# Four graph layers on eight cores: every engine's queue, the loads and the PSUM banks in another order

### What is the reference?

```python
h = relu(layernorm(x)); x = x + L0(h, adj)      # attention, then k = 0..2 hops:
    e = leaky_relu(sj[:, None, :] + si[:, :, None] + ab)
    transition = adj * exp(e) / (sum(adj * exp(e), -1) + 1e-12)
    H = sum_k (transition^k @ h) @ Wk[k] + bk[k]; return relu(H)
h = relu(layernorm(x)); x = x + L1(h, adj)      # Wh = h @ W; softmax over axis 1 of leaky_relu(Wh1 + Wh2^T)
    h_prime = attention @ Wh; return elu(h_prime)
h = relu(layernorm(x)); x = x + L2(h, adj)      # three times adj @ (x @ W) + b, relu between
h = relu(layernorm(x)); x = x + L3(h, nodemask, adj, adj)
    q, k, v = heads(h @ W_qkv)                  # 8 heads of 64
    attn = softmax(masked(q @ k^T * scale)) * 0.33 + 0.33 * adj + 0.33 * exp(-adj)
    return (attn @ v) @ W_out + b_out
```

### Which lines change?

All lists are put in another order: the loads and stores, GpSimd's, ScalarE's, VectorE's and TensorE's steps, and the PSUM bank of every tile, with the waits that follow from them. The idle matmuls get banks of their own and stand singly, each a step of the list; there are 22 in place of 23. The wait for the first two small loads is split in two, one semaphore each. The instructions inside a step stay as they are. TensorE's list below is cut to its beginning; it goes on in the same way for all 8 pairs.

```diff
-    WARM_UP = 13
+    WARM_UP = 12
         BANK = {
-            "T_h0": (2, 5, 2, 5, 3, 6, 4, 3),
+            "T_h0": (1, 4, 2, 3, 1, 3, 4, 3),
...
-            "warm": (0,),
+            "warm": (0, 1, 2, 2, 2, 3, 3, 3, 0, 4, 1),
...
             load_bias_rows()
+            load_weight("w1")
+            load_x(3)
+            load_w1_t()
+            load_adj(1)
             load_weight("k0")
-            load_x(3)
-            load_adj(1)
-            load_w1_t()
-            load_weight("w1")
+            load_adj_t(1)
+            load_weight("wq")
+            load_weight("wout")
             load_weight("g1")
...
-            def keep_clock(count):
+            def keep_clock(i, count, /, **after):
+                free(after)
+                if i == 1:
+                    pe.wait_ge(sem["const_set"], 1)
                 for _ in range(count):
-                    mm(bank("warm", 1), warm[:, 0:P], warm[:, :])
+                    mm(bank("warm", i), warm[:, 0:P], warm[:, :])
...
             def attention0(**after):
                 free(after)
-                pe.wait_ge(sem["att_in"], 32)
+                pe.wait_ge(sem["cols_in"], 16)
+                pe.wait_ge(sem["wv_t_in"], 16)
...
-            pe.wait_ge(sem["const_set"], 1)
-            keep_clock(WARM_UP)
-            pe.wait_ge(sem["const_set"], 3)
-            keep_clock(3)
+            keep_clock(1, WARM_UP)
             attention_constant()
-            keep_clock(1)
+            keep_clock(2, 1)
+            f_transpose0(1)
+            keep_clock(3, 1)
+            keep_clock(4, 1)
+            keep_clock(5, 1)
             attention0()
-            keep_clock(1)
-            f_transpose0(1)
-            keep_clock(3)
-            f_hop2_hi(1, att0=1)
+            keep_clock(6, 1)
+            keep_clock(7, 1)
+            keep_clock(8, 1)
+            f_hop2_hi(1)
             f_hop2_lo(1)
-            biases(c0=1)
-            keep_clock(1)
+            biases()
             f_logits0(1)
+            f_hop1(1)
             f_transpose0(2)
-            f_hop1(1, sup2=1)
-            attention1(bias_rows=1)
-            f_trans_T(1, trans=1)
+            attention1()
+            f_trans_T(1)
+            f_hop2_hi(2)
+            f_transpose0(3, trans_T=1)
+            f_agg1(1)
             f_hop0(1, bias_rows=1)
-            f_agg1(1)
-            f_hop2_hi(2, sup2=1, h0_lo=2)
             f_agg0(1)
             f_hop2_lo(2)
-            f_transpose0(3, h0_lo=1)
-            keep_clock(1)
-            f_logits0(2, sup2=2)
-            f_hop0(2, trans_T=1)
-            f_hop1(2, x1=1)
-            f_trans_T(2, att1_cols=1)
-            f_hop2_hi(3, agg1=1)
+            f_hop2_hi(3, att1_cols=1)
+            f_logits0(2)
+            f_hop1(2)
+            keep_clock(9, 1, x1=1)
+            f_hop0(2)
+            f_trans_T(2)
+            keep_clock(10, 1)
+            keep_clock(11, 1)
+            f_transpose1(1)
...
```

More of the change, by code:

```diff
@@ L423, in _ @@
             power(1, 2)
+            masks(1)
             power(2, 1)
+            power(0, 5)
+            x2_bias(1)
             power(1, 3)
-            power(0, 5)
+            power(0, 6)
+            power(1, 4)
             distance(1)
-            power(0, 6)
-            x2_bias(1)
-            power(1, 4)
+            power(2, 2)
+            power(3, 1)
+            power(0, 7)
+            bias(1)
+            power(1, 5)
             x2_bias(2)
-            power(2, 2)
-            masks(1)
@@ L463, in _ @@
             distance(5)
+            x2_bias(6)
+            power(3, 5)
             masks(5)
-            x2_bias(6)
+            power(2, 7)
+            masks(6)
             bias(5)
-            x3_bias(4)
+            power(1, 8)
             distance(6)
-            masks(6)
-            power(3, 5)
-            power(1, 8)
+            x3_bias(5)
+            masks(7)
             bias(6)
+            power(3, 6)
             x2_bias(7)
-            power(2, 7)
-            x3_bias(5)
+            power(2, 8)
@@ L737, in _ @@
             s_sup_b(1)
-            f_trans_T(5)
+            f_elu(2)
+            f_agg1(5)
+            f_h1(4)
             f_exp1(3)
-            f_h0(6)
-            f_agg1(5)
-            high_part("wout", D)
+            f_apply2(2)
+            f_wh(4)
+            f_zt(2)
             f_neg(3)
-            f_wh(4)
+            s_h3(1)
+            f_sup2(6)
+            relu_hi(1, 2)
+            f_logits1(4)
+            relu(1, 2)
             f_elu(3)
-            f_apply2(2)
-            f_sup2(6)
@@ L748, in _ @@
             f_row_logit(6)
[L749 to L750 removed]
+            s_k_01(1)
+            f_exp1(4)
             f_exp0(6)
[L752 to L753 removed]
+            f_exp_adj(2)
+            s_sup_a(2)
             s_q(1)
[L755 to L771, removed]
             relu_hi(2, 2)
             relu(2, 2)
+            f_neg(4)
+            f_trans_T(6)
+            s_exps(0, 1)
+            f_h0(7)
+            f_elu(4)
+            s_sup_b(2)
+            f_apply2(3)
+            s_exps(2, 1)
+            f_sup2(7)
+            f_agg1(6)
+            s_exps(1, 1)
+            f_zt(3)
+            s_exps(3, 1)
+            f_h1(5)
@@ L774, in _ @@
+            relu_hi(1, 3)
+            f_row_logit(7)
+            relu(1, 3)
+            s_v(1)
+            f_apply2(4)
+            s_h3(2)
+            f_wh(5)
+            f_exp0(7)
             s_sup_a(3)
[L775 to L778, removed]
+            f_zt(4)
+            f_logits1(5)
+            s_k_01(2)
+            s_q(2)
             relu_hi(2, 3)
+            f_trans_T(7)
             relu_hi(1, 4)
+            f_exp1(5)
@@ L801, in _ @@
[L801 to L810, removed]
+            s_exps(1, 2)
+            s_ot(0, 1)
+            s_exps(2, 2)
+            f_exp_adj(3)
+            s_sup_b(3)
+            f_h1(6)
+            f_neg(5)
+            f_elu(5)
+            s_exps(0, 2)
+            s_exps(3, 2)
+            s_sup_a(4)
@@ L811, in _ @@
             f_agg1(7)
             f_wh(6)
+            f_apply2(5)
+            s_v(2)
+            s_h3(3)
+            f_h0(8)
+            f_logits1(6)
+            f_zt(5)
+            f_exp1(6)
+            relu_hi(1, 5)
+            s_k_01(3)
+            s_q(3)
+            relu(1, 5)
+            relu_hi(2, 4)
+            f_neg(6)
+            relu(2, 4)
+            s_ot(0, 2)
+            f_elu(6)
+            s_ot(1, 2)
+            s_exps(1, 3)
+            s_exps(2, 3)
+            s_exps(0, 3)
@@ L832, in _ @@
+            s_exps(3, 3)
+            f_sup2(8)
+            f_row_logit(8)
             s_v(3)
-            relu(1, 5)
             f_zt(6)
-            f_h0(8)
+            f_wh(7)
             s_h3(4)
-            f_wh(7)
-            f_sup2(8)
             relu_hi(1, 6)
-            s_sup_a(5)
             relu(1, 6)
+            f_logits1(7)
+            s_q(4)
+            s_k_01(4)
+            f_exp0(8)
+            s_ot(1, 3)
             relu_hi(2, 5)
+            s_ot(0, 3)
             relu(2, 5)
-            f_row_logit(8)
+            f_exp1(7)
@@ L878, in _ @@
             s_exps(3, 5)
             f_zt(7)
+            f_h1(8)
             s_exps(1, 5)
+            s_sup_b(6)
+            relu_hi(1, 7)
+            s_exps(2, 5)
+            relu(1, 7)
             s_v(5)
+            s_h3(6)
             f_wh(8)
-            s_h3(6)
             f_logits1(8)
-            relu_hi(1, 7)
-            relu(1, 7)
             f_exp1(8)
+            f_neg(8)
+            s_sup_a(7)
+            f_elu(8)
             s_k_01(6)
-            f_neg(8)
-            f_elu(8)
@@ L1253, in _ @@
             f_stats2(2)
+            f_h1_lo(4)
             f_att1(3)
-            f_h0_lo(6)
-            f_wh_logits(4)
+            norm_shift(2, 2)
             s_x3(1)
             s_stats3(1)
-            norm_shift(2, 2)
-            f_pos(3)
-            s_apply3(1)
+            f_wh_logits(4)
+            s_apply3(1)
+            f_zt_lo(2)
+            f_hops(5)
+            f_cap(4)
+            s_h3_lo(1)
+            f_x1(5)
+            f_pos(3)
+            f_stats0(7)
+            f_maxima1(4)
@@ L1305, in _ @@
+            s_apply3(2)
+            s_rsum(2, 1)
+            s_probs(2, 1)
+            f_wh_logits(5)
+            s_rsum(3, 1)
+            s_rsum(1, 1)
+            y_lo(1, 3)
+            f_x1(6)
+            s_probs(1, 1)
+            s_h3_lo(2)
+            f_transition(7)
             s_probs(0, 1)
             s_at(2, 1)
-            s_apply3(2)
-            s_rsum(1, 1)
-            y_lo(2, 3)
-            f_apply1(6)
-            s_probs(1, 1)
-            s_rsum(3, 1)
-            s_at(0, 1)
@@ L1314, in _ @@
-            s_h3_lo(2)
+            s_at(1, 1)
+            f_zt_lo(4)
+            f_stats1(6)
+            s_probs(3, 1)
             f_cap(5)
-            s_probs(3, 1)
-            f_transition(7)
-            f_h1_lo(6)
             f_apply0(8)
             s_k_23(2)
```

(351 more changed lines are left out.)

862 lines of the change are left out of this document (296 added, 566 removed), and 40 rows, old and new, of the table BANK.

### What did one profiled run look like?

One profiled execution on the slowest core, in us unless ns is written; L12 is line 12 of the kernel. 1 busy time (PEld: TensorE's weight loads), 2 busy tenths in 40 slices (PEclk: granted clock), 3 DMA queues, 4 the chain that ended last, 5 costly groups with the idle time before them and its releaser, 6 DMA issues.

```text
span 298.1 us, 7304 instructions; the slowest of 8 cores (296.3 to 298.1 us)
## 1 busy us (share of the span) xinstructions
PE 291.0 (98%) x2433; PEld 269.8 (91%) x2433; DVE 244.1 (82%) x905; ACT 193.0 (65%) x630; POOL 72.5 (24%) x98
## 2 busy tenths in 40 slices
PE   8999899999999999999999999999999999999995
PEld 3698799999999999989999999999999999989895
DVE  2699899999989998898998626898997868648994
ACT  1546865789757884794659662955865785428671
POOL 2101112324461043023413041613120334400001
PEclk9999999999999999999999999999999999999999
DMA  5955451200010000020000000100000001100002
GB/s 138 287 160 146 62 166 35 56 18 20 0 40 0 2 18 3 4 70 2 18 3 36 2 0 2 54 2 0 8 31 2 0 2 38 36 2 0 2 3 71
DMA packets 14895, 11.49 MB, mean 39 GB/s; under 512 B 2949, under 2 KB 13962, under 8 KB 14858
## 3 DMA queue, kind: packets, MB, share of 16 engines
q1 hardware_dynamic: 14858, 11.03, 13.2%
HBM read 8.93 MB, written 2.10 MB: 37 GB/s over the span
## 4 chain that ended last, share of the span: by engine, by line
PE 87%; DVE 5%; DMA 3%; ACT 1%; issue 1%; POOL 1%; SPq 1%; DVEq 0%; ACTq 0%
PE ps L1561 77%; PE ps L1864 5%; PE ps L1575 3%; DMA x<-x 3%; POOL rstd L365 1%; DVE stats L943 1%; DVE hn L956 1%; PE ps L1732 1%; PE ps L1693 1%; ACT area_a L664 1%; PE ps L1671 1%; DVE ot_lo L1165 0%; DVE h_lo L967 0%; SPq L266 0%; DVE edge L1015 0%
## 5 line engine op out<-in xcount | busy, mean ns | idle before, releaser
L365 POOL TENSOR_TENSOR rstd<-veps,expo 128x2 f32<-128x2 f32 x32 | 25.3, 791 | 107.7 <-DVE veps L951 107.6
L664 ACT ACTIVATE area_a<-ps,row_max 128x128 f32<-128x128 f32 x128 | 45.5, 404 | 8.4 <-DVE row_max L1143 8.4
L1143 DVE CUSTOM_DVE_ANT_0 ps<-penalty,ps 128x128 f32<-128x128 f32 x128 | 32.4, 325 | 2.0 <-PE ps L1561 2.0
L664 ACT ACTIVATION_READ_ACCUMULATOR area_a<-ps,row_max 128x1 f32 x128 | 31.1, 244 | 0.0
L943 DVE BATCH_NORM_STATS2 stats<-x 128x6 f32<-128x256 f32 x64 | 23.8, 413 | 4.5 <-DMA x<-x 4.3
L1561 PE MATMUL ps<-k_lo,h_hi 128*128 128x256 f32 (+1 forms) x96 | 27.0, 292 | 0.1
L404 POOL TENSOR_TENSOR x_biased<-x,bias_rows 128x512 f32<-128x512 f32 x8 | 10.6, 1323 | 63.7 <-DVE x L1174 48.4
L1561 PE MATMUL ps<-k_hi,h_hi 128*128 128x256 f32 (+1 forms) x96 | 26.1, 282 | 0.0
L1160 DVE TENSOR_TENSOR area_b<-ps,bias_T 128x512 f32<-128x512 f32 x32 | 21.3, 683 | 3.9 <-PE ps L1864 3.7
L1561 PE MATMUL ps<-k_hi,h_lo 128*128 128x256 f32 (+1 forms) x96 | 24.2, 294 | 0.0
L1153 DVE TENSOR_TENSOR area_a<-area_a,inv_exps 128x512 f32<-128x512 f32 x32 | 22.0, 690 | 0.3
(11 more groups left out here) (167 smaller groups left out, 929.5 us busy)
## 6 DMA issues: line engine op xcount, KB each, us to landing
x<-x SPq DMA_DIRECT2D x8, 256.0 KB, 3.6
out_x<-x SPq DMA_DIRECT2D x8, 256.0 KB, 2.2
area_a<-l_wqkv SPq DMA_DIRECT2D x3, 512.0 KB, 7.2
adj_ij<-adj SPq DMA_DIRECT2D x8, 128.0 KB, 5.5
adj_ji<-adj_t SPq DMA_DIRECT2D x8, 128.0 KB, 2.3
area_b<-l_wk SPq DMA_DIRECT2D x3, 256.0 KB, 7.3
area_c<-l_w SPq DMA_DIRECT2D x2, 256.0 KB, 8.5
area_c<-l_wout SPq DMA_DIRECT2D x1, 512.0 KB, 7.4
```

Source lines behind the costliest of these rows:

```text
L365: gp.tensor_tensor(rstd[k][n % 2][:, :], veps[k][n % 2][:, :], expo[:, :], ALU.pow).then_inc(sem[f"rstd{k}"], 1)
L664: e = act.activation(half(exps, q)[:, i, :], bank(f"dots{q}", n)[:, i * N:(i + 1) * N], ACT.Exp, bias=half(row_max, q)[:, i:i + 1], scale= ...
L1143: last = dve.tensor_tensor_reduce(out=scores, in0=penalty[n % 2][:, q // 2, :], in1=scores, scale=1.0, scalar=CAP, op0=ALU.add, op1=ALU.mi ...
```

### What were the times without the change?

| | before |
|---|---|
| median of 3 runs | 299.8 us (299.55 to 300.05) |
| profiled execution, its own time | 299.88 us |
| its span, slowest core | 298.1 us (cores 296.3 to 298.1) |
| granted TensorE clock | 0.999 to 1.000 on all cores |
| busy ScalarE | 193.0 us (65%) |
| busy GpSimd | 72.5 us (24%) |
| chain that ended last | PE 87%, DVE 5%, DMA 3% |
| DMA | 11.49 MB, mean 39 GB/s |

### What happened to the run time?

New time over old: 1.0103, so slower.

The changed kernel takes 302.7 us (median of 5 runs, 301.84 to 303.94), the kernel before, in the same comparison, 299.76 us (299.28 to 300.05). The ratio is 1.0103, with a 95% interval of 1.0076 to 1.0131: slower by 1%, or 2.9 us. The profiled execution took 302.7 us with a span of 300.8 us. The granted clock is 0.998 to 1.000 on every core, and it plays no part. Executions in which cores of one die showed a lower granted clock took up to 13% longer and are left out of every ratio here.

The account below looks back on a forecast made before the run. The prediction took TensorE's own queue as the bound, 291.0 us busy of a 298.1 us span. Its terms, -0.4 - 1.0 + 0.4 = -1.0 us, gave 298.8 us, in a range from 296.0 to 301.8.

Parts of the forecast that it names:

- TensorE's queue bounds the kernel and its work does not change: TensorE, whole span: its own queue is the bound, 291.0 us busy of 298.1 us; the same matmuls in another order.
- Its changes from fp32 to fp32r products: TensorE's queue: hand-counted changes between full fp32 and fp32r products give about 79 runs before and after; small gaps cancel.
- TensorE showed no gap from 40 to 150 us before: TensorE in the kernel before, read from the profile: no gap between matmuls from 40 to 150 us.
- Waits dropped from the queue save nothing: TensorE's queue: dropped waits save nothing where satisfied; two products with a wait between keep their 0.12 us of pitch.
- Fewer idle matmuls ahead of the first product: TensorE before the first product with k2: 19 idle matmuls in place of 21, one more behind; -0.4 us.
- half of the waits in the ramp: Ramp: transposes freed from the attention columns, w1 loaded ahead of k0; half of 2.0 us of waits saved, -1.0 us.
- New waits from an order that fits less well: Somewhere in the reordered queues, no place given: new waits, +0.4 us.
- strongest way to the other side: VectorE, nearly full from 40 to 100 us: one late result holds TensorE some tenths of a us per pair; 302 us.
- The rival that the PSUM banks cost the time: Theory C of the follow-ups: PSUM banks dealt anew cost; another bank for pair 2's Y2 gains about 0.8 us; no chance given.

### Why was the prediction wrong?

The prediction was 298.8 us, a gain of 1.0 us; measured were 302.7 us, a loss of 2.9 us and outside the range of 296.0 to 301.8 us. Lost time below is what the starts of TensorE's matmuls take beyond their distances in undisturbed runs of equal ones, as the mean of the 8 cores.

- *TensorE's queue bounds the kernel and its work does not change.* Right. With its matmuls at the distances of undisturbed runs it needs 280.5 us before and 280.3 us after, of spans of 298.1 and 300.8 us. Its changes from fp32 to fp32r products were rightly cancelled: the traces have 78 of them before and 77 after. That TensorE showed no gap from 40 to 150 us before holds for its busy time; by its starts it lost 1.5 us from 50 to 150 us.
- *Waits dropped from the queue save nothing.* Right: TensorE has 103 waits fewer and gained nothing that shows, and in either kernel an fp32r product behind a wait follows its neighbour, in the median, at the same distance as one without.
- *Fewer idle matmuls ahead of the first product are worth 0.4 us, and half of the waits in the ramp, the first 50 us, 1.0 us.* The size was somewhat small. The first product with the layer's weights k2 starts at 9.58 us in place of 9.94 us (mean of the cores), and by 50 us the lost time is 4.7 us in place of 6.4 us. The half was a guess, and which of the moved steps brought the gain is not settled. With VectorE's copy of the logits of pair 1 moved alone, in the kernel before, TensorE's wait for it halved and a larger one came two steps later, and the kernel took 300.35 us, a ratio of 1.0022.
- *New waits from an order that fits less well: 0.4 us.* This is the step that failed. From 50 us on the lost time is 10.6 us in place of 5.9 us: 4.7 us of new waits, twelve times the term. The prediction named a result that stands too late in VectorE's queue and holds TensorE as its strongest way to the other side, with 302 us, but gave no reason for the 0.4 us that it kept for it in its sum. It also looked for it where VectorE is fullest, from 40 to 100 us, and for the order of VectorE's own queue alone; of the 4.7 us 1.7 us arose from 50 to 100 us, the largest waits came later, and what made VectorE late was GpSimd.

The main cause of the slowdown is where GpSimd's steps now stand, through VectorE. GpSimd is busy 25% of the span, and the prediction did not mention it. In the changed kernel a power for a layer norm (128x2) stands behind 3.3 us of mask work, so that VectorE stands still for 2.58 us at 130 us. Three 128x512 additions run beside VectorE steps whose results TensorE needs next (twice the normalised input hn, once the low part y_lo), and stretch these from about 0.75 to 1.60, 1.69 and 1.83 us. TensorE loses 1.31, 0.85 and 0.79 us for it, 2.95 us in all. VectorE's steps beside GpSimd's were longer than usual by 7.6 us in all, against 3.4 us in the kernel before (steps over 0.1 us above the median of their kind). With the power alone moved ahead of the masks the mean span fell by 0.7 us, with one addition alone moved away by 0.85 us (0.73 in place of 1.69 us for hn). With four GpSimd steps moved, and one VectorE step so that the third addition comes earlier, the changed kernel took 300.51 us: its ratio to the kernel before fell from 1.0103 (1.0076 to 1.0131) to 1.003 (1.0021 to 1.004). All else stayed as changed, banks and loads and the order of TensorE and ScalarE. The mending was not free of new collisions: the third addition now stretched another VectorE step from 0.68 to 1.56 us, for which TensorE lost 0.53 us.

The Trainium skill, in the page "SBUF — State Buffer", section "Who interferes with whom", says that VectorE and GpSimd share one pair of ports, and that whichever instruction takes it first holds it until it ends while the other one is blocked. The traces agree in the main: the three VectorE pairs took 0.86, 0.95 and 1.07 us longer, and what was left of GpSimd's addition when they began was 1.12, 1.21 and 1.22 us. It also goes the other way: a product on VectorE that had begun at 247.16 us kept its usual 0.66 us, and the addition that began at 247.30 us took 1.66 us in place of 1.28. VectorE steps with one input from PSUM do not change beside the same additions (h_lo 0.68 us with and without).

The rival that the PSUM banks cost the time did not hold where it was tried. With the bank of one product changed, and its wait of 0.84 us gone, the mean span stayed at 300.15 us (300.11 in the changed kernel) and two later waits grew by the same amount. What holds TensorE there is a VectorE step of 128x2, which takes 1.01 us beside a fourth 128x512 addition in place of 0.17 us, and 0.63 us ahead of a hop of pair 6 follow a power and an hn beside another GpSimd step in the same way. These two waits, 1.5 us, were left in the mended kernel, and no run took them away; that GpSimd causes them is read from the traces. They are most of the 1.7 us that both the changed and the mended kernel lose from 50 to 100 us beyond the kernel before, and about as much as the ramp gained.

By the mean span of the 8 cores over all undisturbed executions the mended kernel is only 0.3 us longer than the one before (297.6 and 297.3 us). The rest of the 0.9 us between their times comes from the slowest core, which lies 1.05 us above the mean in place of 0.60 us; the cores differ in the ramp, for a reason that was not tested.

### What carries over to other kernels?

Where every engine's queue is written out, look at each small step on a lightly used engine that another engine's next step waits for, and see what stands ahead of it: the largest waits came from the engine that is busy 25%, not from the order of those with 82 or 97%. Keep GpSimd's two-input additions away from VectorE steps that work from SBUF and that TensorE waits for; the length of the VectorE step does not matter, as one of 128x2 was held for 0.84 us. A collision cost nothing where TensorE had other products to do. A wait that was taken away by making VectorE's result early gave time back where VectorE had slack behind it (15 to 17 of 20 us busy). It came back at the next steps where only the bank was changed and VectorE stayed late, and where a VectorE step was moved ahead in a full stretch (9.1 of 10 us busy).

### What was not expected of the hardware?

- The pair of hn instructions (fp32, SBUF to SBUF, 128x256 each) took 0.73 us alone and 1.60 to 1.69 us beside a 128x512 addition of GpSimd; only the first was held, and it ended 0.15 us after the addition; the probabilities' product with two SBUF inputs took 0.68 us alone and up to 1.56 us. The addition itself went from 1.28 to 1.53 and 1.66 us at two of the places.
- Beside GpSimd's mask step (one uint8 input) a single hn instruction kept its 0.41 us, and the statistics step of the layer norm kept its 0.41 us beside every GpSimd step.
- In the mended kernel TensorE's lost time behind 50 us was the same on all eight cores to 0.1 us, while up to 50 us it differed by 1.3 us. The busy time of the page rose by 1.0 us in the changed kernel although it has one matmul less, through short gaps that it hides.
